# Identity products around the first maxima of two attention stages of a six-layer transformer kernel

## What was changed

In each of the two attention stages the third call of identity products has 52 instead of 58 and the fourth 26 instead of 40. Behind each of the first six maxima of tick 0 stands a new call of three products, ahead of whatever TensorE does next in that head's slot. A new call has the number 2, so that it waits for nothing. Per stage 20 products go and 18 come.

```diff
-WARM_THIRD = 58
-WARM_LOADS = 40
+WARM_THIRD = 52
+WARM_LOADS = 26
+WARM_MAXIMA = 3
...
             m = H * (t - 1) + h - SCORES_LAG
             add("scores", m // H, m % H)
             add("max", t, h)
+            if t == 0 and h < SCORES_LAG:
+                add("warm", 2, WARM_MAXIMA)
             if t == 0:
                 for at, kind in FIRST_TICK:
                     if at == h:
```

## What the kernel has to compute

```python
q = (x @ Wq).reshape(B, S, 16, 8).transpose(0, 2, 1, 3)
k, v = x @ Wk, x @ Wv              # first layer: one head shared by all; others: 16 heads
scores = einsum('bhqd,bkd->bhqk', q, k) / sqrt(8)
attn = softmax(scores, axis=-1)
out = einsum('bhqk,bkd->bhqd', attn, v).transpose(0, 2, 1, 3).reshape(B, S, 128)
x = x + out @ Wo
...
x = x + L0_attn(layernorm(x)); x = x + L0_xattn(layernorm(x), ctx); x = x + L0_ffn(layernorm(x))
x = x + L1_attn(layernorm(x)); x = x + L1_xattn(layernorm(x), ctx); x = x + L1_ffn(layernorm(x))
```

## Baseline

| | before |
|---|---|
| median of 3 runs | 833.73 us (833.41 to 837.83) |
| profiled execution: its own time, its span | 833.86 us, 832.1 us |
| mean granted TensorE clock (1.00 is full speed) | 0.91 |
| TensorE (PE) busy | 694.1 us, 83% |
| VectorE (DVE) busy | 565.7 us, 68% |
| ScalarE (ACT) busy | 407.0 us, 49% |
| GpSimd (POOL) busy | 419.6 us, 50% |
| maxima reductions, mean of one | self_cross 681 ns, relative 683 ns |
| identity products | 166 in each of the two stages, median 273 ns from start to modelled end |
| first stackK load of self_cross, of 18 to 24 us | issued at 19.19 us, landing after 3.2 us |
| stackK loads of relative, of 580 to 589 us | the first issued at 582.70 us, median landing after 4.8 us |
| granted clock, 25 to 26, 26 to 27, 27 to 28 us | 1.00, 0.61, 0.50 |

### Profiler output for the unedited kernel

One profiled execution on the slowest core, in us unless ns is written; L12 is line 12 of the kernel. 1 busy time (PEld: TensorE's weight loads), 2 busy tenths in 40 slices (PEclk: granted clock), 3 DMA queues, 4 the chain that ended last, 5 costly groups with the idle time before them and its releaser, 6 DMA issues. The chain is left out here.

```text
span 832.1 us, 16407 instructions
## 1 busy us (share of the span) xinstructions
PE 694.1 (83%) x5640; PEld 491.6 (59%) x5640; DVE 565.7 (68%) x1257; ACT 407.0 (49%) x848; POOL 419.6 (50%) x522
## 2 busy tenths in 40 slices
PE   7799999999999986999950766677799999887961
PEld 6456666566665575788840436666556655476751
DVE  5477887788788737445436879994577878735653
ACT  5347767667776711555521441101147766635530
POOL 6332534554551235777744439933444551434774
PEclk9679999999999987999985897879979999978996
DMA  6433434544752020111123100001566633010114
GB/s 175 125 91 82 123 86 97 136 110 94 149 119 41 2 53 12 54 53 52 53 81 83 18 2 0 1 1 52 129 162 136 151 98 59 3 52 20 51 55 123
DMA packets 73149, 62.07 MB, mean 75 GB/s; under 512 B 10058, under 2 KB 65034, under 8 KB 72906
## 3 DMA queue, kind: packets, MB, share of 16 engines
q1 hardware_dynamic: 69102, 52.90, 25.9%
q0 software_dynamic: 3968, 8.13, 3.3%
HBM read 34.39 MB, written 26.18 MB: 73 GB/s over the span
## 5 line engine op out<-in xcount | busy, mean ns | idle before, releaser
L631 DVE TENSOR_REDUCE self_cross_mx<-self_cross_maxP 128x2 f32<-128x512 f32 x256 | 163.1, 681 | 57.4 <-PE self_cross_maxP L725 56.4
L560 ACT ACTIVATE self_cross_prob<-self_cross_scoresP 128x512 f32<-128x512 f32 x256 | 139.7, 603 | 41.0 <-PE self_cross_scoresP L747 40.0
L725 PE MATMUL self_cross_maxP<-stackK,stackQ 96*128 96x256 bf16 x512 | 103.8, 287 | 3.5 <-DVE self_cross_mx L631 1.8
L631 DVE TENSOR_REDUCE relative_mx<-relative_maxP 128x2 f32<-128x512 f32 x128 | 82.0, 683 | 34.4 <-PE relative_maxP L725 34.0
L747 PE MATMUL self_cross_scoresP<-stackQ,stackK 98*128 98x256 bf16 x512 | 98.2, 276 | 3.0 <-DMA stackQ<-self_cross_mparts 2.8
L560 ACT ACTIVATE relative_prob<-relative_scoresP 128x512 f32<-128x512 f32 x128 | 69.8, 599 | 27.4 <-PE relative_scoresP L747 26.8
L443 POOL TENSOR_TENSOR self_cross_parts<-self_cross_qk,self_cross_parts 128x512 bf16<-128x512 f32 x15 | 17.3, 1156 | 119.1 <-ACT self_cross_parts L530 58.7
L1310 POOL DMA_INDIRECT result_rows<-ffn_y,ffn_put x62 | 61.0, 985 | 21.9 <-issue 15.5
L1305 POOL DMA_INDIRECT stackQ<-token_rows,ffn_take x62 | 60.1, 969 | 23.5 <-issue 17.7
L762 PE MATMUL self_cross_outP<-self_cross_prob,Vp 128*32 128x256 f32 x1024 | 69.4, 389 | 1.2 <-ACT self_cross_prob L560 1.2
L1536 DVE TENSOR_TENSOR ffn_hlo<-ffn_hTP,ffn_hhi 128x512 fp32r<-128x512 f32 (+1 forms) x62 | 36.5, 590 | 46.7 <-ACT ffn_hhi L1393 46.7
(11 more groups left out here) (354 smaller groups left out, 1581.6 us busy)
## 6 DMA issues: line engine op xcount, KB each, us to landing
stackQ<-part_scratch SPq DMA_DIRECT2D x48, 192.0 KB, 3.4
part_scratch<-self_cross_parts SPq DMA_DIRECT2D x32, 192.0 KB, 2.5
stackK<-part_scratch SPq DMA_DIRECT2D x32, 192.0 KB, 4.8
part_scratch<-self_cross_parts SPq DMA_DIRECT2D x32, 128.0 KB, 2.3
self_cross_raw<-experts SPq DMA_DIRECT2D x8, 512.0 KB, 3.7
ffn_late<-result_rows SPq DMA_DIRECT2D x12, 256.0 KB, 4.2
part_scratch<-relative_parts SPq DMA_DIRECT2D x16, 192.0 KB, 2.7
relative_raw<-experts SPq DMA_DIRECT2D x8, 384.0 KB, 4.1
```

The lines of the kernel that those rows point to most:

```text
L560: act.activation(prob[q % 2][:, m % QUAD, :, :].rearrange("p b c -> p (b c)"), scoresP[m % SBANKS][:, :, :].rearrange("p b c -> p (b c)"), ...
L631: dve.tensor_reduce(mx[v % 2][:, :, k:k + 1], maxP[m % 2][:, :, :], AX.X, ALU.max).then_inc(s_max, 1)
L725: ins = pe.matmul(maxP[m % 2][:, c, :], stackQ[v % STACKS][0:ROWS_MAX, k, c * P:(c + 1) * P], stackK[v % STACKS][0:ROWS_MAX, head_of(v, k) ...
```

## Measured

Faster: a run takes 0.50% less time than it did.

| | before | after |
|---|---|---|
| median of 13 runs each | 833.73 us (828.92 to 838.35) | 830.14 us (825.67 to 832.56) |
| ratio, 95% interval | | 0.9950 (0.9929 to 0.9971) |
| profiled execution: its own time, its span | 833.86 us, 832.1 us | 831.03 us, 829.3 us |
| mean granted TensorE clock of the profiled execution (1.00 is full speed) | 0.910 | 0.917 |
| first scores of the first stage | 48.31 us | 45.27 us |

The change makes the kernel faster by 0.3 to 0.7%: the medians lie 3.6 us apart, the ratio stands for 4.2 us.

The account below looks back on a forecast made before the run. Each stage's start was taken as a chain of latencies, with TensorE nearly full behind tick 0. Earlier starts 0.7 + 1.0, new products - 0.4 and clock 4.4 gave 5.7 us, so 828.0 us, range 825.0 to 835.5.

Parts of the forecast that it names:

- the products behind the maxima would hold the clock in the first stage: First stage, tick 0: three products behind each maximum fill TensorE's gaps enough to keep full clock, as the later stage did.
- this would be worth 4.4 us: First stage, first maximum to first scores: 25.1 us would become the later stage's 20.7 us, a gain of 4.4 us.
- the first stage would start 0.7 us earlier: First stage: fourteen products fewer end near 21.8 us; the first maximum waits for the keys' load, starting about 0.7 us earlier.
- the later stage would start about 1 us earlier: Later stage: the load lands near 587.5 us against a first maximum at 588.57, so about 1 us earlier.
- the new products would take back 0.2 us in each stage: Tick 0, each stage: new products standing before queries and keys that are ready cost perhaps 0.2 us.
- the terms add up: Both stages' starts: 0.7 + 1.0 - 0.4 + 4.4 = 5.7 us gained, with nothing downstream absorbing the clock's gain.
- its way to the other side: Gaps before first maxima; clock falls in the later stage too (about 4.4 us lost) and first: 838.5 us; slower 0.13.

## Review

### Why the prediction came out as it did

The prediction said 828.0 us, in a range of 825.0 to 835.5, faster. Measured were 830.14 us and a ratio of 0.9950 (0.9929 to 0.9971): the direction held, and the gain of 5.7 us that it summed up was about 4.2 us (0.0050 of 833.73 us), 2.4 to 5.9 us by the interval. The sum came near it partly by luck: two of its terms were too large, one was too small and one was not seen, as told below.

**The main cause.** The gain comes from the two parts together. With both, the ratio was 0.9950 (0.9929 to 0.9971), and 0.9954 (0.9934 to 0.9973) with six products more in the first of the two rows. With the shorter rows alone it was 1.0008 (0.9991 to 1.0026), nothing; with the products behind the maxima alone it was 1.0006 (0.9982 to 1.0030) and 0.9979 (0.9952 to 1.0007) in two sets, no gain clear of noise. With the whole change in the first stage alone it was 0.9977 (0.9946 to 1.0008), in the later stage alone 0.9975 (0.9945 to 1.0006): about half from each, though neither is clear of 1 by itself.

The traces show where the time goes. The shorter rows let the later stage's first maximum start when its data lands, 1.7 to 1.8 us sooner. With them alone, or with products of only 8 columns behind the maxima, the clock fell to 0.50 about 3 to 7 us behind that maximum (three traces); with the full products it fell 13 to 15 us behind it, as it does where nothing is changed. From the later stage's first row of products to its first scores it took 37.26 and 37.51 us with both parts, 38.91 to 39.10 us with neither, 38.8 us with the products alone, and 38.14 and 40.59 us with the shorter rows alone. In the first stage both parts brought the first scores to 45.27 and 46.06 us, from 47.10 to 48.38 us. The means differ by 1.6 us in the later stage and 2.3 us in the first, 3.9 us in all, close to the measured gain, though the first stage's share rests on two traces against three that lie 1.3 us apart.

**That the products behind the maxima would hold the clock in the first stage: right, in most traces.** The clock was at 1.00 from 24 to 40 us, where before it had been at 0.52 from 26 to 32 us and at 0.50 until past 50 us. Both traces with the products alone had it too, until 38 and 37 us, and so had that with the change in the first stage alone, until 37 us; in six traces without full products there the clock fell at 24 to 31 us. With the row of 52 put back to 58, one trace shows a fall (0.72 from 24 to 30 us) all the same, so the products make the fall rarer and later and do not exclude it. The Trainium skill, "TensorE: Matmul & The Clock Gate", section "What's actually happening", says that the chip's look at TensorE's activity runs freely and is not tied to a kernel's start. Two traces of the same kernel, with shorter rows alone, agree: their first maxima came at 22.19 and 22.09 us, and one was at full clock until 30 us, the other at half from 24 us.

**That this would be worth 4.4 us: too much, and this is the term that was mis-sized.** It was taken as the difference of two stages of one trace, 25.1 and 20.7 us from first maximum to first scores. The pair of traces before and after shows 25.14 and 21.84 us, 3.3 us. Over all traces it is less: without full products behind the maxima 23.8 to 25.7 us, with them 21.84, 22.05, 22.44, 22.85 and 24.41 us. Nor was the later stage at full clock all that way: it was at 0.50 from 604 us on, and its first scores came at 609.30 us. And the stages differ in more than the clock: the first has an additional product and an addition for a bias between its first maximum and the next unit's transpose, 0.87 us from that product to the transpose before the change, which the later stage lacks. In the first stage, too, the clock falls before the first scores even with the products, at 40 us in the changed kernel.

**That the first stage would start 0.7 us earlier: did not happen.** Six products fewer in the row ahead left 2.51 us without work instead of 1.67 before the second row, the clock fell to 0.50 during that row, and 26 products took 4.68 us, as long as 40 at full speed had taken (4.54 us): 23.43 us for the first maximum, 0.26 us later than before. With the row ahead put back to 58 products the idle time was 1.73 us, the 26 ran at full speed (3.01 us) and the first maximum came at 22.57 us. The prediction had foreseen new gaps only behind the second row, ahead of the first maximum. It cost little: with the row of 58 the kernel took 829.64 us, ratio 0.9954 (0.9934 to 0.9973), the same as the change.

**That the later stage would start about 1 us earlier: more, 1.8 us.** The landing of the load was taken from the median of two loads (4.8 us); the maximum needs only the first, which was issued at 579.32 us in the kernel after and had landed by 583.38 us, 4.1 us later.

**That the new products would take back 0.2 us in each stage: not seen.** In the later stage of the two traces with the products alone it took 38.82 and 38.79 us from the first row to the first scores, no longer than the 38.91 to 39.10 us with nothing done.

**That the terms add up: wrong.** The prediction took each part as worth its own term. The shorter rows alone had ratio 1.0008 (0.9991 to 1.0026), with the first maxima earlier by 1.1 and 1.8 us in an ordinary trace: without products behind the maximum the clock was at 0.50 three microseconds later, and from the later stage's first maximum to its first scores it took 24.2 us instead of 20.7. The prediction had this fall in the later stage as its way to the other side; with the products in place the clock fell no sooner there than 13 us behind the first maximum. The products alone had ratios 1.0006 (0.9982 to 1.0030) and 0.9979 (0.9952 to 1.0007): in one trace the row of 40 fell into half clock, took 6.21 us instead of 4.54 and put the first maximum off to 25.66 us. The fall lengthened the row of 26 in the changed kernel by the same 1.67 us (4.68 instead of 3.01 us); but the short row had half a microsecond of waiting for the load to give, so that there it put the first maximum off by 0.9 us, and behind the row of 40 by 2.3 us, part of which is that row's later start.

**What stays open.** Products of 8 columns instead of 256 in the same places gave 830.39 us, ratio 0.9967 (0.9947 to 0.9987), although the one trace of that kernel, of an execution at 836.74 us, has half clock from 27 to 50 us. The mean clock of its nine executions was 0.906 in the median, below the 0.911 of the kernel before on the same chip, and its time was lower all the same; with the full products alone the mean clock rose to 0.920 and 0.918 and the time did not fall clear of noise. That the clock carries the whole gain of the products is therefore argued from the starts of the traces and not shown by the times, which speak against it in part; what else narrow products do is open. Nor is it shown what put the shorter rows alone at the time of the kernel before in most executions: a trace of 832.64 us has the loss at the start of both stages, and one of 829.20 us, the fastest of its set, has little of it. The mean clocks fit such a loss, 0.902 in the median of its twelve executions where the kernel before had 0.911.

### What to carry to other kernels

A row of filler products that holds a clock up should end before the data that it waits for lands, and it pays to have something for TensorE to do behind that point: the shorter rows alone gave nothing here, the products alone no gain clear of noise, both together 0.5%. Such a row also delays what stands behind it, and more if the clock falls in it (26 products took 3.01 us at full clock and 4.68 us with a fall), so it should be as short as the wait allows. Where the clock's course differs from one execution to the next, a term read from one trace is a sample: compare several traces of the stretch before giving it its full size.

### What the runs showed of the hardware

The clock fell after stretches of broken work without a long pause. In the second trace of the shorter rows alone the longest idle time behind the later stage's first maximum was 1.30 us, TensorE was busy 1.38 of 3 us from 584 to 587 us, and then the clock was at 0.50. Such a pause does not decide it alone: the kernel before had one of 1.29 us at the same place, behind a longer row of products, and kept 1.00 for about 14 us. The Trainium skill, "TensorE: Matmul & The Clock Gate", section "A second HAM failure mode: psum-queue depth-cycling", tells of a kernel whose short pauses between groups of products made the clock go up and down. The trace of the shorter rows agrees as to the fall, which came with pauses of 1.3 us and less.

Once down, the clock stayed down through much work: from 587 to 604 us it was 0.50 with TensorE busy 14.86 of 17 us. Before the change it was the same from 28 to 52 us (0.50). The row of 26 identity products in the changed kernel, back to back from 18.92 us, had 0.50 from 20 to 22 us, and from 24 us until 40 us the clock was at 1.00.
